# Attention kernel: order of the second value projection and the output projection within a phase, and place of the value copy among the seeds

### What does this kernel compute?

```python
qh = (q @ W_qs).reshape(B, Lq, N_HEAD, K_DIM)          # q is x
kh = (k @ W_ks).reshape(B, k.shape[1], N_HEAD, K_DIM)  # k and v are the context
vh = (v @ W_vs).reshape(B, v.shape[1], N_HEAD, V_DIM)
attn = jnp.einsum('bqhd,bkhd->bhqk', qh, kh) / temperature   # sqrt(64)
attn = jax.nn.softmax(attn, axis=-1)
out = jnp.einsum('bhqk,bkhd->bqhd', attn, vh).reshape(B, Lq, N_HEAD * V_DIM)
out = out @ fc_w + fc_b
x = out + residual
mu = jnp.mean(x, axis=-1, keepdims=True)
var = jnp.mean(jnp.square(x - mu), axis=-1, keepdims=True)
return (x - mu) * jax.lax.rsqrt(var + LN_EPS) * ln_g + ln_b
```

### Which lines change?

In phases 2 to 13 the order on TensorE was: first piece of values, first tile of the second piece, first half of the output, second tile of the second piece, second half of the output. It becomes: both pieces of values, then both halves of the output. The banks of all of them stay the same. On ScalarE the copy of the second piece moves from behind both seeds of the next two chunks to between them, in all phases that have such a copy.

```diff
--- before.py
+++ after.py
@@ -107,12 +107,10 @@
             order += [(("max", PENULT), SINGLE)]
         if turned_in(n, 1) is not None:
             order += [(("turn", 1, turned_in(n, 1)), (1,))]
-        if n >= 2:
-            order += [(("out", n - 2, 0), (0,))]
         if values_of(n):
             order += [(("v", values_of(n), 2 * (n % 2) + 1), (1,) if n >= 2 else SINGLE)]
         if n >= 2:
-            order += [(("out", n - 2, 1), SINGLE)]
+            order += [(("out", n - 2, 0), (0,)), (("out", n - 2, 1), SINGLE)]
         if n == PENULT:
             order += [(("max", LAST), (1,))]
         order += swept("left", 3, LEFT) + swept("right", 3, RIGHT) + swept("extra", 3, EXTRA)
@@ -518,22 +516,20 @@
                 eng.wait_ge(turned_lo, TURNS * (n // PAIRS) + CC + CC * (half + 1))
                 project(("k", n, half), 1, cT, n // PAIRS * LK + half * 512)
 
-            def project_v(g, j, tiles=(0, 1)):
-                key = ("v", g, j)
-                to = take(key) if 0 in tiles else bank(key)
+            def project_v(g, j):
+                to = take(("v", g, j))
                 b = g // (GROUPS // B)
                 if j == 0:
                     eng.wait_ge(turned_lo, TURNS * (b + 1))
                     eng.wait_ge(wv_split, g + 1)
-                for t in tiles:
+                for t in range(2):
                     at = b * LK + (2 * j + t) * P
                     for i, (wp, ap) in enumerate(PRODUCTS):
                         for c in range(CC):
                             last = nc.tensor.matmul(to[:, t * 2 * P:(t + 1) * 2 * P], cT[ap][:, c, at:at + P],
                                                     wv[wp][:, c, :], start=(i == 0 and c == 0),
                                                     stop=(i == len(PRODUCTS) - 1 and c == CC - 1))
-                if 1 in tiles:
-                    last.then_inc(aux_done, 1)
+                last.then_inc(aux_done, 1)
 
             def sweep(s):
                 n, i = divmod(s, SWEEPS)
@@ -719,14 +715,9 @@
                     max_rows(PENULT)
                 if turned_in(n, 1) is not None:
                     turn(1, turned_in(n, 1))
-                if values_of(n) and n >= 2:
-                    project_v(values_of(n), 2 * (n % 2) + 1, (0,))
-                    project_out(n - 2, 0)
-                    project_v(values_of(n), 2 * (n % 2) + 1, (1,))
-                    project_out(n - 2, 1)
-                elif values_of(n):
+                if values_of(n):
                     project_v(values_of(n), 2 * (n % 2) + 1)
-                else:
+                if n >= 2:
                     project_out(n - 2, 0)
                     project_out(n - 2, 1)
                 if n == PENULT:
@@ -858,9 +849,9 @@
                 if turned_in(n, 1) is not None:
                     turn_hi(1, turned_in(n, 1))
                 seed_scores(c + 6)
-                seed_scores(c + 7)
                 if values_of(n):
                     keep_v(values_of(n), 2 * (n % 2) + 1)
+                seed_scores(c + 7)
                 if n == LAST:
                     heads_hi(n - 1)
                 exps(c + 6)
```

### Where does the old version spend its time?

How to read it: one execution, slowest core, us unless ns; L and a number is a source line. 1 busy time by engine, 2 the same in 40 slices (tenths; PEclk the granted TensorE clock), 3 DMA queues, 4 the chain that set the end, 5 groups by cost and what they waited for, 6 DMA issues and landing times.

```text
span 438.3 us, 7021 instructions
## 1 busy us (share of the span) xinstructions
PE 423.7 (97%) x2539; PEld 264.1 (60%) x2539; DVE 280.1 (64%) x405; ACT 311.0 (71%) x384; POOL 362.5 (83%) x245
## 2 busy tenths in 40 slices
PE   5999999999999999999999999999999999999994
PEld 4675666556576665657665565766556576654443
DVE  2867566565575555667565565756566575779787
ACT  3346687877877778696787869678786977857750
POOL 4508868899989988898898988899898997979952
PEclk9999999999999999999999999999999999999999
DMA  6630203011030201102030110302012010102011
GB/s 219 213 94 4 76 1 110 1 51 37 1 109 0 87 1 51 60 3 85 1 97 14 52 36 3 108 1 86 1 51 61 4 60 1 61 1 61 1 61 49
DMA packets 19651, 22.08 MB, mean 50 GB/s; under 512 B 3489, under 2 KB 16673, under 8 KB 19617
## 3 DMA queue, kind: packets, MB, share of 16 engines
q1 hardware_dynamic: 19328, 20.58, 15.1%
q10 hardware_dynamic: 288, 1.05, 0.7%
HBM read 20.32 MB, written 1.31 MB: 49 GB/s over the span
## 4 chain that ended last, share of the span: by engine, by line
PE 91%; DVE 4%; issue 2%; DMA 1%; ACT 1%; POOL 0%; POOLq 0%; SPq 0%; DVEq 0%
PE heads L606 26%; PE st L591 20%; PE aux L507 11%; PE aux L532 10%; PE aux L552 9%; PE aux L647 5%; PE heads L507 5%; PE aux L615 3%; DVE piece L915 1%; DMA wqk_raw<-in_L_xattn_W_ks 1%; PE st L574 1%; PE aux L498 1%; PE st L552 0%; DVE stats L1018 0%; DVE recip L978 0%
## 5 line engine op out<-in xcount | busy, mean ns | idle before, releaser
L399 POOL TENSOR_TENSOR ksum<-ksum,probs 128x1024 f32<-128x1024 f32 x84 | 199.9, 2380 | 32.5 <-ACT probs L799 26.1
L799 ACT ACTIVATE probs<-st 128x1024 f32<-128x1024 f32 x128 | 124.3, 1023 | 66.0 <-PE st L591 60.2
L922 DVE TENSOR_REDUCE piece<-aux 128x1 f32<-128x512 f32 x114 | 74.6, 686 | 82.9 <-PE aux L552 82.9
L606 PE MATMUL heads<-probs,v 128*64 128x512 f32 x512 | 118.5, 600 | 0.0
L809 ACT ACTIVATE st<-seed 128x1024 f32<-128x1024 f32 x118 | 117.7, 1029 | 1.1 <-DMA seed<-maxima 1.1
L915 DVE TENSOR_REDUCE piece<-aux 128x2 f32<-128x1024 f32 x63 | 77.1, 1223 | 18.2 <-PE aux L552 18.2
L606 PEld LDWEIGHTS heads<-probs,v 128*64 128x64 f32 x512 | 33.3, 136 | 64.0 <-issue 49.0
L552 PE MATMUL aux<-k_hi,q_hi 64*128 64x512 f32 x240 | 54.0, 442 | 1.8 <-DVE piece L915 0.7
L591 PE MATMUL st<-q_hi,k_hi 64*128 64x512 f32 x256 | 51.8, 395 | 0.0
L591 PE MATMUL st<-q_hi,k_lo 64*128 64x512 f32 x256 | 51.2, 390 | 0.0
L591 PE MATMUL st<-q_lo,k_hi 64*128 64x512 f32 x256 | 51.2, 390 | 0.0
(11 more groups left out here) (114 smaller groups left out, 643.1 us busy)
## 6 DMA issues: line engine op xcount, KB each, us to landing
seed<-maxima SPq DMA_DIRECT2D x16, 512.0 KB, 3.6
wqk_raw<-in_L_xattn_W_qs SPq DMA_DIRECT2D x16, 128.0 KB, 2.7
wqk_raw<-in_L_xattn_W_ks SPq DMA_DIRECT2D x16, 128.0 KB, 2.7
wv_raw<-in_L_xattn_W_vs SPq DMA_DIRECT2D x8, 256.0 KB, 4.0
wo_raw<-in_L_xattn_fc_w SPq DMA_DIRECT2D x16, 128.0 KB, 2.1
ctx_raw<-in_ctx SPq DMA_DIRECT2D x3, 512.0 KB, 5.7
y<-in_x ACTq DMA_DIRECT2D x1, 512.0 KB, 3.8
ctx_raw<-in_ctx ACTq DMA_DIRECT2D x1, 512.0 KB, 5.0
```

Source lines behind the costliest of these rows:

```text
L399: eng.tensor_tensor(ksum[n % 2][:, :, :], left[:, :, :], probs[c % 4][:, :, :], ALU.add).then_inc(ksum_done, 1)
L606: last = nc.tensor.matmul(heads[head * DH:(head + 1) * DH, :], v[n // 2 % 2][:, kt, at:at + DH], probs[c % 4][:, head, :], start=(kt == 0) ...
L799: nc.scalar.activation(probs[c % 4][:, :, :], st[c % 2][:, :].rearrange("p (h q) -> p h q", h=2), ACT.Exp).then_inc(exp_done, 1)
L922: nc.vector.tensor_reduce(piece[n % 2][:, half, head:head + 1, qt], sweep_bank(s, head), AX.X, ALU.max, negate=True).then_inc(piece_done, 1)
```

### How long did it take before?

| | before |
|---|---|
| median of 3 runs | 439.8 us (439.76 to 440.31) |
| the profiled execution | 440.09 us, span 438.3 us, granted TensorE clock 0.998 |
| busy: PE / PEld | 423.7 us (97%) / 264.1 us (60%) |
| busy: DVE / ACT / POOL | 280.1 us (64%) / 311.0 us (71%) / 362.5 us (83%) |
| chain that ended last | PE 91%, DVE 4%, issue 2%, DMA 1%, ACT 1% |
| value projections (L532) on that chain | 10% of the span |
| output projections (L647) on that chain | 5% of the span |
| copies of the values (L776, ACT) | 32 of 595 ns, 19.0 us |
| additions of the output (L1011, DVE) | 28 of 688 ns, 19.1 us |

### What was predicted before the run?

The prediction took TensorE to bound the kernel, on 91% of the chain of waits. Twelve phases gaining 0.14 us each, 1.7 us (to 2.4 us), were to bring 439.8 us to 438.0 us, range 436.9 to 439.2 us.

### What happened to the run time?

New time over old: 0.997, so close to no change.

| | before | after |
|---|---|---|
| median time | 439.8 us (439.63 to 441.34, 9 runs) | 438.94 us (438.38 to 439.28, 9 runs) |
| ratio of the times, 95% interval | | 0.997 (0.9961 to 0.9978) |
| span of the profiled execution | 438.3 us | 437.0 us |
| busy: PE / PEld | 423.7 / 264.1 us | 421.5 / 260.5 us |
| busy: DVE / ACT / POOL | 280.1 / 311.0 / 362.5 us | 280.2 / 311.2 / 362.6 us |

The changed kernel is 0.3% faster, 0.22 to 0.39% by the interval; 0.3% of 439.8 us is 1.3 us, and the two profiled spans differ by 1.3 us too. The medians lie only 0.86 us apart, and the means of the same nine runs 1.2 us, so the size of the gain is known to some tenths of a us. The other engines are as busy as before. The time came out of TensorE's chain, and a part of it went back.

The account below looks back on a forecast made before the run.

Parts of the forecast that it names:

- the stall ahead of the output: TensorE, first output half: matmuls late because bank 0 is being copied out; removing this stall takes away 0.21 us a phase.
- the addition becomes the new limit: Sweep behind the output: VectorE's addition releases it at 230.23 instead of 230.37, gaining about 0.14 us a phase.
- The signal: From the end of VectorE's addition to the sweep: 0.11 us; a quicker one raises the gain to 0.2 us a phase.
- The copy itself: ScalarE's second copy of values: comes about 0.7 us earlier and no longer holds the sweep.
- the number of phases: Phases with the changed order: twelve gain 0.14 us each, 1.7 us in all, up to 2.4 us.
- the slack of the seed: Other engines have slack around the changed phases; second seed ends near 230.5, wanted by second chunk's scores at about 231.4.
- where the change acts: Gain, and possible loss from the later seed, counted for twelve phases only.
- the later second seed: ScalarE's seed after the copy: slipping 1.1 us would lose 0.2 us in each of twelve phases, 442.2 us; slower: chance 0.05.

### Why the prediction came near, and which steps of it were off

The measured 438.94 us lies in the range of 436.9 to 439.2 us and on the forecast side; of the 1.8 us forecast, 1.3 us came by the ratio and 0.9 us by the medians. Part of that nearness is luck. The forecast added up 12 x 0.14 = 1.7 us; by the traces the phases with the changed order gave 2.2 us, 0.5 us more, and that made good half of a loss of 1.0 us that the forecast had left out.

**The main cause of the gain.** In each of phases 2 to 12 the sweep behind the output starts 0.20 us sooner, 2.2 us in all. Before, it waited for ScalarE's second copy of values (229.67 and 0.59 us, sweep at 230.37). Two things held that copy at the same moment: its values were complete only behind the first half of the output, and ScalarE wrote two seeds first. With only the copy moved it started at the same time as before, after 0.86 us of idle time spent waiting for the values, and no phase from 2 on gained (the kernel took 441.79 us beside 440.3). With only the matmuls reordered, it again started at the same time, behind the seeds, TensorE waited for it 11 times for 3.2 us, and the kernel took 439.74 us, ratio 0.9991 (0.9981 to 1.0001). Only both together brought the copy forward, from 229.67 to 228.75.

**Right: the stall ahead of the output goes.** The prediction counted 0.21 us for the output's first matmuls that came late because the bank was just being copied out. They now follow at 0.11 us each, 228.56 and 228.67. That alone won nothing, as the reordering without the moved copy shows; it pays only because the sweep behind the output comes free too.

**Right in kind, a little short in size: the addition becomes the new limit.** The prediction let VectorE's addition of the output's first half release the sweep at 230.23, a gain of 0.14 us. It did release it, at 230.21 in a phase that ran 0.02 us late, so 0.18 us; the mean of eleven phases is 0.20. The signal took 0.06 us and not 0.11: the prediction had read 0.11 us from ScalarE's copy to the sweep, and from the end of VectorE's addition it is 0.06. The copy itself came 0.94 us sooner and not 0.7, which changed nothing, as it no longer held the sweep. In the kernel with both seeds first in phases 0 and 1, taking the first head's wait off the addition moved the sweep from 0.36 to 0.21 us behind the output's last matmul, and the whole time not at all (437.61 beside 437.64 us).

**Wrong: the number of phases.** The prediction counted twelve phases, 2 to 13. Phase 13 gains 0.02 us. There the row maxima of phase 14 are turned between the two pieces of values, and VectorE has a part in it. Phase 13 before:

```profile
380.59 0.69 DVE L960 TENSOR_TENSOR negrow<-aux,mask 128x512 fp32r<-128x512 f32 x1 [0.43 <-PE aux L559]
...
381.20 0.70 DVE L971 STREAM_TRANSPOSE den_turned<-den 128x512 f32<-128x512 f32 x1
...
382.22 0.71 DVE L978 STREAM_TRANSPOSE recip<-recip_few 128x512 f32<-128x512 f32 x1
...
382.86 1.39 DVE L1011 TENSOR_TENSOR y<-aux,y 128x512 f32<-128x512 f32 x2
382.87 0.59 ACT L776 ACTIVATE v<-aux 128x512 f32<-128x512 f32 x1
...
383.57 0.22 PEld L552 LDWEIGHTS aux<-k_hi,q_hi 64*128 64x128 f32 x2 [0.26 <-DVE y L1011]
```

VectorE's masking of the maxima (380.59) comes first, and its transpose of the softmax sums (`den`) starts 0.72 us behind the first copy of values (380.48), where in phase 7 it started 0.40 us ahead of that copy (226.88 and 227.28). The addition then waits for VectorE and not for TensorE: the first of the two starts at 382.86, 1.0 us behind the last matmul of its half of the output (381.82), where phase 7 has 0.31. So two things held the sweep before, and they ended almost together: the copy at 383.46 and the first addition, of 0.65 us, at 383.51. The change brings the copy forward, and the addition stays behind VectorE's own work: it starts 1.22 us sooner, in an execution that was 1.21 us ahead in phase 12 already. After:

```profile
381.00 0.71 DVE L969 STREAM_TRANSPOSE recip<-recip_few 128x512 f32<-128x512 f32 x1
...
381.64 1.27 DVE L1002 TENSOR_TENSOR y<-aux,y 128x512 f32<-128x512 f32 x2
...
382.34 0.18 PEld L548 LDWEIGHTS aux<-k_hi,q_hi 64*128 64x128 f32 x2 [0.37 <-DVE y L1002]
```

**Wrong: the slack of the seed, and where the change acts.** The prediction took the other engines to have slack and weighed the later second seed for phases 2 to 13 alone. In those it had the slack: in phase 7 after, the seed ended at 230.27 and the second chunk's scores wanted it at 231.01. But the move of the copy reaches all phases with such a copy, and in phases 0 and 1 the second chunk's scores come without the 1.4 us of output matmuls ahead of them. In phase 0 their weights already had to wait for that seed before (0.41 us); after, they wait for 0.93 us. Phases 0 and 1 lost 0.51 and 0.49 us. This is the reason why less came than was forecast: with both seeds first in phases 0 and 1 and the rest of the change kept, the kernel took 437.64 us, ratio 0.994 (0.9927 to 0.9952) against 0.997 (0.9961 to 0.9978) for the change as it is. The sum that the traces give is 2.20 + 0.02 - 1.00 = 1.2 us, beside 1.3 us between the profiled spans.

The Trainium skill, page "PSUM — Partial Sum Buffer", section "Engine vs sequencer instructions", says that ScalarE's queue is strictly first in, first out. The trace agrees: the second seed of phase 0, which needs nothing from the copy, started at 50.00 behind the copy begun at 49.51, while the seeds begun at 48.55 before ran without a break. With only the copy moved, ScalarE stood idle for 0.86 us until the copy's values were there, and wrote the seed only behind the copy, though the kernel before had written that seed ahead of it.

### What carries over to other kernels?

When an instruction starts late, look for every condition that holds it, since two of them can end at the same moment: here the data and the place in ScalarE's order, and taking away either alone won nothing, while both together won 0.20 us a phase. When an instruction of an in-order engine is moved, go through each place in which the loop runs it and look for its weakest one; an idle time that already names this engine as its releaser ("0.41 <-ACT st") says that there is no slack left. And count the phases by what stands in them: where an extra step makes another engine late, as in phase 13, that engine can take over as the limit, and the phase need not gain.

### What did the runs show of the hardware that was not expected?

Consecutive instructions of ScalarE start sooner than the first one's time says: with only the copy moved, a seed began at 231.46, 0.50 us behind the start of a copy of 0.60 us, and two seeds of 1.02 us take 1.97 us together. In these two rows a sum that adds the full times comes out 0.10 and 0.07 us late. A late release can also hide in the weight load: a load that came 0.05 us late (232.53) left its matmul (232.71) in its step of 0.23 us.
